# A transformer block with self, cross and grouped attention: the context's turns and keys moved behind x's projections

### Which function is being tuned?

```python
# x, ctx: (16, 128, 512) float32; all arithmetic is float32
h = layernorm(x, ln1);  q, k, v = split(h @ w_qkv + b_qkv)            # 16 heads of 32
x = x + attention(q, k, v, ltor_mask) @ w_ao + b_ao
h = layernorm(x, ln2);  q = h @ w_q + b_q;  k, v = split(ctx @ w_kv + b_kv)
x = x + attention(q, k, v, cross_mask) @ w_co + b_co
h = layernorm(x, ln3);  x = x + gelu(h @ w1 + b1) @ w2 + b2
# grouped attention, 32 query heads of 16, 8 key/value heads, keys and values from ctx
o = gqa(x @ Wq + bq, ctx @ Wk + bk, ctx @ Wv + bv, mask) @ Wo + bo
out = layernorm(x + o) * gamma + beta
```

### Which lines change?

The 24 turns of the identity go. TensorE turns only x ahead of the self projections; the context's turns stand behind the queries, and the four groups of cross keys are spread between the steps of the first half of self attention. ScalarE's and VectorE's copies follow that order, and a wait keeps the softmax tiles from being written before the context has been turned. Split unit 0 is loaded right behind x, ahead of the context; the first plain unit comes behind split units 1 to 3 and the mask; `cols` is loaded from ScalarE's queue.

```diff
-JOBS = [("ctx", CROSS, 0), ("ctx", CROSS, 1), ("row", SELF, 0), ("row", SELF, 1),
-        ("k", CROSS, 0), ("k", CROSS, 1), ("k", SELF, 0), ("k", SELF, 1), ("k", SELF, 2), ("k", SELF, 3),
+JOBS = [("row", SELF, 0), ("row", SELF, 1),
+        ("k", SELF, 0), ("k", SELF, 1), ("k", SELF, 2), ("k", SELF, 3),
         ("q", SELF, 0), ("q", SELF, 1), ("q", SELF, 2), ("q", SELF, 3),
...
# sync (loads)
             sp.dma_start(z[:, :, :].rearrange("p j d -> p (j d)"), by_pairs(a["x"])).then_inc(pairs_loaded, 16)
+            load_split(sp, 0)
             sp.dma_start(ctx_rows[:, :, :].rearrange("p j d -> p (j d)"), by_pairs(a["ctx"])).then_inc(ctx_loaded, 16)
-            load_plain(sp, 0)
-            sp.dma_start(cols[:, :], a["cols"]).then_inc(cols_loaded, 16)
-            for n in range(3):
+            for n in range(1, 4):
                 load_split(sp, n)
             sp.dma_start(mask[SELF][:, 0, :], a["mask_self"]).then_inc(mask_loaded[SELF], 16)
-            load_split(sp, 3)
-            load_plain(sp, 1)
+            for n in range(2):
+                load_plain(sp, n)
...
# scalar
-            keep_ctx(0)
-            keep_ctx(1)
+            act.dma_start(cols[:, :], a["cols"]).then_inc(cols_loaded, 16)
+            round_unit(act, 0)
             high_of_rows(SELF, 0)
-            round_unit(act, 0)
             high_of_rows(SELF, 1)
             act.wait_ge(cols_loaded, 16)
-            keep_keys(CROSS, 0)
-            keep_keys(CROSS, 1)
             round_unit(act, 1)
...
-            keep_keys(CROSS, 2)
+            keep_ctx(0)
+            keep_ctx(1)
+            keep_keys(CROSS, 0)
             for n in range(4):
                 exponentials(SELF, n)
             for n in range(4):
                 keep_turned(act, nc.scalar.copy, SELF, n)
+                if n == 1:
+                    keep_keys(CROSS, 1)
             exponentials(SELF, 4)
+            keep_keys(CROSS, 2)
             keep_output(SELF, 0)
...
# vector
-            dve.wait_ge(cols_loaded, 16)
...
             mask_scores(SELF, 1)
+            dve.wait_ge(made["ctx"], B)
             row_max(SELF, 0)
...
# tensor
             pe.wait_ge(ident_set, 1)
-            keep_busy(WARM_START)
-            pe.wait_ge(ctx_loaded, 16)
-            for half in range(2):
-                turn(("ctx", CROSS, half), ctx_rows[:, half, :])
             for half in range(2):
                 turn_rows(SELF, half)
-            keys(CROSS, 0)
-            keys(CROSS, 1)
             for m in range(C):
                 keys(SELF, m)
             for m in range(C):
                 queries(SELF, m)
+            pe.wait_ge(ctx_loaded, 16)
+            for half in range(2):
+                turn(("ctx", CROSS, half), ctx_rows[:, half, :])
 
             scores(SELF, 0)
-            keys(CROSS, 2)
+            keys(CROSS, 0)
             values(SELF, 0)
             values(SELF, 1)
             turn_probs(SELF, 0)
             turn_probs(SELF, 1)
             scores(SELF, 1)
+            keys(CROSS, 1)
             turn_probs(SELF, 2)
             turn_probs(SELF, 3)
             values(GROUPED, 0)
+            keys(CROSS, 2)
             attend(SELF, 0)
             keys(CROSS, 3)
             project_output(SELF, 0)
```

More of the change, by code:

```diff
@@ L53 @@
 PLAIN_RING = 5
-WARM_START = 24
 LARGEST = 3.4e38
@@ L82 @@
 ROW_LOADS = [(SELF, "bv", None), (CROSS, "bv", None), (MLP, "ln_s", None)]
-JOBS = [("ctx", CROSS, 0), ("ctx", CROSS, 1), ("row", SELF, 0), ("row", SELF, 1),
-        ("k", CROSS, 0), ("k", CROSS, 1), ("k", SELF, 0), ("k", SELF, 1), ("k", SELF, 2), ("k", SELF, 3),
+JOBS = [("row", SELF, 0), ("row", SELF, 1),
+        ("k", SELF, 0), ("k", SELF, 1), ("k", SELF, 2), ("k", SELF, 3),
         ("q", SELF, 0), ("q", SELF, 1), ("q", SELF, 2), ("q", SELF, 3),
-        ("k", CROSS, 2), ("v", SELF, 0), ("v", SELF, 1), ("v", GROUPED, 0), ("o", SELF, 0), ("k", CROSS, 3),
+        ("ctx", CROSS, 0), ("ctx", CROSS, 1), ("k", CROSS, 0), ("v", SELF, 0), ("v", SELF, 1), ("k", CROSS, 1), ("v", GROUPED, 0), ("k", CROSS, 2),
+        ("o", SELF, 0), ("k", CROSS, 3),
         ("out", SELF, 0), ("v", CROSS, 0), ("row", CROSS, 0),
@@ L102 @@
 LOWER, UPPER = GENERAL, GENERAL + 1
-JOB_BANK |= {("k", CROSS, 2): LOWER, ("v", SELF, 0): UPPER, ("v", SELF, 1): LOWER, ("v", GROUPED, 0): UPPER,
+JOB_BANK |= {("k", CROSS, 0): LOWER, ("v", SELF, 0): UPPER, ("v", SELF, 1): LOWER, ("k", CROSS, 1): UPPER,
+             ("v", GROUPED, 0): LOWER, ("k", CROSS, 2): UPPER,
              ("o", SELF, 0): LOWER, ("k", CROSS, 3): UPPER, ("out", SELF, 0): LOWER, ("v", CROSS, 0): UPPER,
@@ L114 @@
 JOB_BANK["out", GROUPED, B - 1] = 0
-for _n, _job in enumerate(JOBS[:4]):
+for _n, _job in enumerate((("row", SELF, 0), ("row", SELF, 1), ("ctx", CROSS, 0), ("ctx", CROSS, 1))):
     JOB_BANK[_job] = 2 + _n
@@ L1081, in claim @@
                 return bank(job)
-            def keep_busy(times):
-                for _ in range(times):
-                    nc.tensor.transpose(ps[:, 0, 0:P], ident[:, :], ident[:, :])
             def turn(job, source):
```

### What does the profiler show before the change?

How to read it: one execution, slowest core, us unless ns; L and a number is a source line. 1 busy time by engine, 2 the same in 40 slices (tenths; PEclk the granted TensorE clock), 3 DMA queues, 4 the chain that set the end, 5 groups by cost and what they waited for, 6 DMA issues and landing times.

```text
span 182.7 us, 3913 instructions; the slowest of 8 cores (180.1 to 182.7 us)
## 1 busy us (share of the span) xinstructions
PE 165.8 (91%) x1304; PEld 130.9 (72%) x1304; DVE 131.2 (72%) x473; ACT 103.5 (57%) x343; POOL 54.8 (30%) x57
## 2 busy tenths in 40 slices
PE   6988989999989979896979999999999999999960
PEld 6868988876478449744859898989987787566520
DVE  0677569877775988777679384865751789999963
ACT  2247704987662627796265634644432499999610
POOL 3200000672560087473440000000002076676212
PEclk9999999999999999998799999999999999999998
DMA  5999899989930185000332959796000000000011
GB/s 196 229 325 297 247 318 326 273 258 365 307 120 0 24 261 200 37 0 4 100 132 91 282 148 284 196 314 216 0 4 0 2 0 4 4 0 4 2 61 57
DMA packets 8904, 25.97 MB, mean 142 GB/s; under 512 B 1076, under 2 KB 2868, under 8 KB 8628
## 3 DMA queue, kind: packets, MB, share of 16 engines
q1 hardware_dynamic: 8884, 25.72, 45.1%
HBM read 25.06 MB, written 0.66 MB: 141 GB/s over the span
## 4 chain that ended last, share of the span: by engine, by line
PE 68%; DVE 11%; ACT 6%; issue 5%; POOL 4%; DMA 3%; POOLq 1%; SPq 0%; DVEq 0%; ACTq 0%
PE ps L1106 48%; PE ps L1216 6%; ACT t L551 4%; DMA t<-in_ctx 3%; PE ps L1202 3%; PE ps L1270 3%; PE ps L1091 2%; POOL t L345 2%; DVE t L847 2%; DVE z L704 2%; PE ps L1240 2%; POOL mean_var L448 2%; PE ps L1305 2%; PE ps L1184 2%; DVE ps L829 2%
## 5 line engine op out<-in xcount | busy, mean ns | idle before, releaser
L551 ACT ACTIVATE t<-t,neg_max 128x128 f32<-128x128 f32 x128 | 49.6, 391 | 7.9 <-DVE neg_max L847 7.7
L345 POOL TENSOR_TENSOR t<-t,recip 128x512 f32<-128x512 f32 x30 | 31.5, 1056 | 60.8 <-DVE recip L731 60.8
L286 ACT CAST w_hi<-stage 128x1024 fp32r<-128x1024 f32 x22 | 22.8, 1048 | 16.0 <-DMA stage<-in_units 14.8
L1106 PE MATMUL ps<-xT_hi,w_hi 128*128 128x256 f32 x96 | 26.6, 284 | 1.2 <-ACT kT_cross L539 1.2
L290 DVE TENSOR_TENSOR w_lo<-stage,w_hi 128x1024 fp32r<-128x1024 f32 x22 | 26.6, 1219 | 1.2 <-ACT w_hi L286 1.2
L1106 PE MATMUL ps<-xT_hi,w_lo 128*128 128x256 f32 x96 | 26.5, 284 | 0.4 <-DVE w_lo L290 0.3
L1106 PE MATMUL ps<-xT_lo,w_hi 128*128 128x256 f32 x96 | 26.3, 284 | 0.0
L459 POOL TENSOR_TENSOR X<-X,rows 128x512 f32<-128x512 f32 x8 | 11.1, 1392 | 46.9 <-PE ps L1091 44.0
L551 ACT ACTIVATION_READ_ACCUMULATOR t<-t,neg_max 128x1 f32 x128 | 24.2, 189 | 0.0
L1216 PE MATMUL ps<-ident,t 128*128 128x128 f32 x124 | 18.6, 278 | 1.5 <-ACT pT L331 1.1
L1106 PE MATMUL ps<-w_plain,oT 128*128 128x512 f32 x40 | 19.2, 602 | 0.7 <-ACT oT L562 0.7
(11 more groups left out here) (109 smaller groups left out, 291.3 us busy)
## 6 DMA issues: line engine op xcount, KB each, us to landing
stage<-in_units SPq DMA_DIRECT2D x22, 512.0 KB, 5.9
w_plain<-in_units SPq DMA_DIRECT2D x11, 512.0 KB, 6.9
k_blocks<-in_units SPq DMA_DIRECT2D x4, 512.0 KB, 12.3
rows<-in_rows SPq DMA_DIRECT2D x1, 1280.0 KB, 17.7
rows<-in_rows SPq DMA_DIRECT2D x1, 1024.0 KB, 17.8
rows<-in_rows SPq DMA_DIRECT2D x1, 576.0 KB, 7.5
z<-in_x SPq DMA_DIRECT2D x1, 512.0 KB, 3.7
t<-in_ctx SPq DMA_DIRECT2D x1, 512.0 KB, 6.1
```

The lines of the kernel that those rows point to most:

```text
L286: nc.scalar.copy(w_hi[:, n % RING, :], stage[:, n % STAGES, :]).then_inc(unit_high, 1)
L345: multiply(tn, tn, recip[:, at % T_RING, :].unsqueeze(2).to_broadcast([P, QUAD, P]), ALU.mult).then_inc(probs_done, 1)
L551: ins = nc.scalar.activation(tn, tn, ACT.Exp, bias=neg_max[:, at % T_RING, i:i + 1], scale=-1.0, accum_out=sums[:, at % T_RING, i:i + 1])
L1106: mm = nc.tensor.matmul(dst, stationary[s], moving[m], start=first and n == 0, stop=last and n == len(passes) - 1)
```

### How long did it take before?

| | before |
|---|---|
| times of two runs, us | 186.31 and 195.69, median 191.0 |
| profiled execution: time / span of its slowest core, us | 184.54 / 182.7 |
| spans of the eight cores, us | 180.1 to 182.7 |
| mean granted TensorE clock of the cores | 0.981 to 0.998 |
| busy share: TensorE / VectorE / ScalarE / GpSimd | 91% / 72% / 57% / 30% |
| chain that ended last: TensorE / VectorE / ScalarE | 68% / 11% / 6% |
| HBM read | 25.06 MB, 141 GB/s over the span |

### What did the forecast say?

TensorE was taken to bound the kernel from setup's end to the first output projection, after a VectorE chain. Terms -2.0 + 4.8 - 1.0 + 2.0 = +3.8 on 186.3 made 190.1; predicted 190.0 us, 80% range 185.5 to 194.0.

### Faster or slower?

Change in run time: +1.3%.

| | before | after |
|---|---|---|
| times, us | median 195.85 of 10 runs, lowest 185.16 | median 188.88 of 11 runs, lowest 187.93 |
| ratio after to before | | 1.0129, 95% interval 1.0084 to 1.0174 |
| profiled execution: time / span of its slowest core, us | 184.54 / 182.7 | 187.90 / 186.1 |
| spans of the eight cores, us | 180.1 to 182.7 | 182.1 to 186.1 |
| busy share: TensorE / VectorE / ScalarE | 91% / 72% / 57% | 86% / 70% / 56% |

The kernel is slower by 1.3%, about 2.4 us on a kernel before of 186.3. The two medians can't be compared: six of the ten runs of before took 195.7 us or more and the others 185.2 to 187.8, and the ratio leaves such runs out.

What follows compares the result with a forecast made beforehand.

Steps and rivals of the forecast that it cites:

- Moved work: Context's turns and two groups of cross keys move into the stretch up to the first output projection that TensorE bounds: +4.8 us.
- Idle time filled: TensorE's idle time from 26 to 42 us, 1.0 us in all, is filled, mostly by the context's turns: -1.0 us.
- Slow start without the identity turns: Without the identity turns, the first 4 us or so of the stream run at about half rate: +2.0 us, least certain.
- Earlier stream: At the start, columns on their own queue and first weights right behind x let the self projections begin earlier: -2.0 us.
- The opposite case: Slow start costs nothing and half the moved keys hides in softmax waits: 185.7 us, no change; within 2% given 0.42.

### Why was the prediction half right: the moved work holds, three other terms don't?

The main cause of the measured loss is the moved work. The context's turns and two groups of cross keys had filled time in which TensorE waited for x and its weights; behind the self projections they lie in a stretch that TensorE bounds. From the first scores to the first addition of an output, the cores took 19.64 us before and 22.38 after. With TensorE's order changed alone, and loads, columns and identity turns as before, it was 22.37 as well, and the kernel took 190.1 us, 2.0% more than before (1.1 to 3.0%), of which a start at half rate is a part. With the columns' queue changed alone, and no work moved, the stretch stayed at 19.65.

The prediction said 190.0 us, 3.8 more than the 186.3 it counted from; measured were 188.9 and a ratio of 1.0129, or 2.4 us. It called slower by over 2% the likeliest class, and the loss stayed below that. It also set a base of its own beside the printed median of 191.0, against which its 190.0 reads as a gain of 1.0 us, where the kernel became slower. Its terms, against the means of eight cores at the first addition of an output (46.52 before, 49.46 after, 2.94 more), where "the stream" is that of the self projections, from the first matmul on the low part of the weights (15.49 us before, 14.65 after):

- **Moved work, forecast +4.8.** Measured 4.7: the turns 0.87, and two groups at 1.92 each. Right.
- **Idle time filled, forecast -1.0.** Measured -1.7: 0.58 ahead of the scores, as forecast, and 1.1 behind them, where 3.84 us of added work made the stretch 2.74 longer. The step that failed was to read idle time as what a window's busy time leaves, 0.42 us there. Waits inside a group of matmuls vanish from such a sum: eight turns of softmax results took 1.43 us before and 1.04 after, both counted as busy. From start to start of the groups the waits of before add up to 0.9 us between 36.3 and 40.1 us, and the chain of waits leaves TensorE for the softmax until 38.5 us.
- **Slow start without the identity turns, forecast +2.0.** The step that failed most, in its size and in its cause. From the stream's start to the first scores the changed kernel spent 12.43 us, less 0.87 for the turns, against 11.39 less 0.58 of idle time before: +0.75. The start is at half rate, but part of it passes in x's turns and in waits: the stream's matmuls were 0.21 us apart only until 16.6 us in the mean, 1.9 us of stream in place of the 4 that were forecast, and 0.12 us apart from there. Nor was it the absence of the identity turns that brought it. With only TensorE's order changed and those turns in place, the same sum gives +1.15: TensorE idled ahead of the stream, and the granted clock read 0.50 on all eight cores from 13 to 15 us. With only the identity turns left out, the stream ran at 0.12 us a matmul from its start, since the context's work ahead of it had taken the slow phase. So this loss belongs to the moved work too. Put back into the changed kernel, the identity turns gave 190.7 us, ratio 1.021, where an idle stretch of 3.4 us behind them had taken the granted clock of a core to 0.50, until 20 us.
- **Earlier stream, forecast -2.0.** Measured -0.84. On four cores it was -1.7 (13.8 us), on the other four nothing (15.5): these had x at 6.0 to 6.7 us in place of 4.9. The prediction took it that a small load on a queue of its own is free. With that queue alone added to the kernel before, four cores had x at 6.5 us; with the columns on the load queue in the changed kernel, none later than 5.95, and its ratio was 1.010, inside the changed kernel's interval. The queue isn't all of it: in the kernel before without its identity turns, columns on the load queue, two cores had x at 6.1 and 6.2.

Together -0.84 + 4.7 - 1.7 + 0.75 = 2.9 us. Two errors made the loss too large by about 2 us, and one too small by 1.2; that the sum came as near as it did is in part luck. The opposite case named there, half of the moved keys hidden in the softmax's waits, fell short: about 1 of 3.84 us hid. Its 185.7 us also halved the context's turns along with the keys; with half of the keys alone it comes to 186.3.

With the columns on the load queue the stream started 0.55 us earlier and the scores didn't: its matmuls stayed 0.21 us apart until 17.1 us in the mean, against 16.6, which cost 0.50 us. What stays open: why the slow phase ends at different times from core to core (14.8 to 18.5 us in the changed kernel), why one core of two gets its x late, and why the second queue widens that. The 2.9 us in the profiled executions against 2.4 by the ratio lies inside the interval (1.6 to 3.2 us).

### What carries over to other kernels?

Work that fills a wait is free where it stands and costs its full length less what it fills where it goes: before moving it, measure the waits of the new place on the chain of waits and from start to start, not as the rest of a window's busy time. Work that fills a wait also keeps TensorE going for what follows, so look at the rate of the matmuls behind the hole that a move leaves. Filler turns at the start pay only if work follows before the clock is taken back; check the granted clock over the whole gap, and the rate of the matmuls where the record reads full. A small load on a second queue right at the start went with a later landing of the large one that all wait for, so look at the landing on every core, since the slowest sets the time.

### What did the runs show of the hardware?

- Neighbouring cores (0 and 1, 2 and 3, and so on) get their first load at different times, and a second load on another queue goes with a wider gap. In the three kernels that issue 22.5 KB of columns at the same moment as 512 KB of x, one core of each pair had x 3.6 to 4.5 us after its issue and the other after 5.2 to 6.9, with statistics starting 1.9 us apart in the mean; in the five with one queue it was 3.3 to 4.4 and 4.2 to 5.5 us, 0.95 apart. Which of the two is late changes from run to run. In 11 executions of the changed kernel the faster core of a pair took 183.5 us in the mean and the slower 186.0, the pairs differing by 0.1 to 4.1. The windows of core 4 of the changed kernel, an early one (length, busy times, clock, DMA share, GB/s):

```profile
3.00:4.00 1.00, 0.00 (x0) 0.00 (x0) 0.00 (x0) 0.00 (x0) 0.00 (x0) 1.00 0.95 297
```

  and of its neighbour, core 5, a late one:

```profile
3.00:4.00 1.00, 0.00 (x0) 0.00 (x0) 0.00 (x0) 0.00 (x0) 0.00 (x0) 1.00 0.66 179
```

  Core 4 has 297 GB/s and core 5 has 179, each between 3 and 4 us of its own span. The Trainium skill, HBM Reference, Specifications, says that the two cores of a domain share its bandwidth and that each gets about half when both stream. The pairing agrees with the trace. Whether the split is uneven at one and the same moment is not shown, since the two spans need not start together, and a core that starts a little later would look like this too.
- The columns landed together with x each time (4.0 and 3.8 us, 5.9 and 5.7), although they are a twentieth of its size. They aren't fewer pieces: the profile records 128 packets of 180 bytes for the columns and 128 of 4 KB for x, and on core 5 of the changed kernel those of the columns start between 2.7 and 6.3 us, with x there at 6.57. The Trainium skill, DMA: Bandwidth & Descriptors, Queues, rings and completion order, says that each DMA engine takes turns between queues, a packet at a time. If what the profile lists is such a packet, two loads of as many packets end together by that rule, and the trace agrees.
- The granted clock reads 1.00 in a stretch where TensorE does 10 matmuls in 2 us against 19 at full rate, as long as it has only just begun to work; once it has worked and idled, nearly the same rate, 11 in 2 us, shows as 0.50.
